# A perceiver block on one core: value products in pairs of steps, and output sums through memory

## The edit

The value products of two steps are issued together, after the scores of the odd step, and `probs` gets a seventh slot, which lies where the normalised input `xn` stood. The fold on TensorE is gone: `oT` of each pair is stored to memory, and strips of it are gathered so that each row of 128 partitions is one element of eight heads, with the four groups side by side and the row sums broadcast to 16 partitions. VectorE adds the four groups and takes reciprocals, in the loop for two of four sets and behind it for the other two, and GpSimd multiplies. The result stands turned already, so that its transposes go. The strips lie where the first down weights were loaded; those are now loaded and split later. The second expert's weights are split on GpSimd after VectorE's low part of the third normalised input rather than beside it. The score rows of the maxima are also written in another order. The core of the diff:

```diff
-PROBS = 6
+PROBS = 7
+HALF_PAIRS = PAIRS // (B * KIN)
+SUMS_AT = (172, 206)
+SCALES_AT = (164, 198, 240)
+SUM_PARTS = 4
+STORE_AT = {2 * pair + 6: (pair,) for pair in range(PAIRS - 3)}
+GATHER_AT = {21: (0, 1), 22: (2, 3), 25: (4, 5), 26: (6, 7), 30: (8, 9), 31: (10, 11)}
...
-def fold_due(step):
-    pair = step // PAIR_STEPS - 1
-    return pair if step % PAIR_STEPS == 1 and pair >= 0 else None
+def sum_due(a):
+    for n, first in enumerate(SUMS_AT):
+        part, off = divmod(a - first, 4)
+        if off == 0 and 0 <= part < SUM_PARTS:
+            return n, part
+    return None
...
-        if fold_due(s) is not None:
-            order.append(("fold", fold_due(s), 0))
-    return order + [("fold", PAIRS - 1, 0)]
+    return order
...
-            probs = of_phase("probs", [P, PROBS, UT * Q])
+            probs_main = of_phase("probs_main", [P, PROBS - 1, UT * Q])
+        def probs(g):
+            slot = g % PROBS
+            return probs_main[:, slot, :] if slot < PROBS - 1 else xn[:].rearrange("p t e -> p (t e)")
...
+        unused = xnT[:].bitcast(BF16).rearrange("p a t -> p (a t)")
+        strips = V_flat[:, 4096:4096 + 2 * FT * E].rearrange("p (s k q) -> p s k q", s=2, k=4)
+        aT = V_flat[:, 7680:8704].rearrange("p (n q) -> p n q", n=B * KIN)
...
+            def store_o(pair):
+                sp.wait_ge(oT_ready, pair + 1)
+                sp.dma_start(o_rows[pair], oT[:]).then_inc(o_out, 16)
+            def gather_o(pair):
+                n = pair // HALF_PAIRS
+                sp.wait_ge(o_out, 16 * (pair + 1))
+                if n:
+                    sp.wait_ge(aT_ready, n)
+                else:
+                    sp.wait_ge(pv_done, STEPS // 2)
+                rows = o_rows[pair].rearrange("(k r) (s q) -> r k s q", k=4, s=2)
+                for side in range(2):
+                    at = (2 * (pair % HALF_PAIRS) + side) * D
+                    sp.dma_start(strips[at:at + D, 0], rows[0:D, :, side]).then_inc(strips_in, 16)
+                    sp.dma_start(strips[at:at + D, 1],
+                                 rows[D:D + 1, :, side].broadcast_to([D, 4, Q])).then_inc(strips_in, 16)
...
                     sp.wait_ge(pv_done, STEPS // 2)
                 if 0 <= late < 2:
                     load_up(late, late)
-                if 2 <= late < 4:
-                    load_down(late - 2, late - 2)
                 if late == 4:
                     for m, w in enumerate((sq, sk, sv)):
                         sp.dma_start(self_w[:, m], w).then_inc(self_in, 16)
+                for pair in STORE_AT.get(half, ()):
+                    store_o(pair)
+                for pair in GATHER_AT.get(half, ()):
+                    gather_o(pair)
+            store_o(PAIRS - 3)
+            gather_o(PAIRS - 4)
+            gather_o(PAIRS - 3)
+            for pair in range(PAIRS - 2, PAIRS):
+                store_o(pair)
+                gather_o(pair)
+            sp.wait_ge(aT_ready, B * KIN)
+            for e in range(2):
+                load_down(e, e)
             with sp.Fori(0, NE // 2 - 1) as i:
                 for s in range(2):
                     e = sp.snap(i * 2 + (s + 2))
...
+            def scale_sums(n):
+                pool.wait_ge(strips_summed, n + 1)
+                pool.tensor_tensor(aT[:, n, :], o_sum[:, 0, :], o_sum[:, 1, :], ALU.mult).then_inc(aT_ready, 1)
...
+                if g in SCALES_AT:
+                    scale_sums(SCALES_AT.index(g))
+            scale_sums(B * KIN - 1)
...
-            pool.wait_ge(xn_ready, 3 * T)
+            pool.wait_ge(xnT_split, T)
             low_weights(0, 1)
             with pool.Fori(0, NE // 2 - 1) as i:
                 for j in range(2):
...
-            def copy_aT(first, last):
-                for t in range(first, last):
-                    act.wait_ge(aT_ps, t + 1)
-                    act.activation(aT[:, t, :], BANK[t][:, 0:E], ACT.Copy).then_inc(aT_ready, 1)
-                act.activation(probs[:, g % PROBS, c * 512:(c + 1) * 512], ring[:, TURN["scores", g, c] % RING, :],
+                act.activation(probs(g)[:, c * 512:(c + 1) * 512], ring[:, TURN["scores", g, c] % RING, :],
...
             def copy_oT(pair):
+                if pair:
+                    act.wait_ge(o_out, 16 * pair)
-
-            def store_o(pair):
-
-                turn = TURN["fold", pair, 0]
-                act.wait_ge(ring_full, turn + 1)
-                act.activation(O[:, 2 * pair:2 * pair + 2, :, :].rearrange("p n t d -> p (n t d)"),
-                               ring[:, turn % RING, 0:4 * (D + 1)], ACT.Copy).then_inc(ring_done, 1)
-            for kind, n, c in JOBS[:-1]:
+            for kind, n, c in JOBS:
-                elif kind == "fold":
-                    store_o(n)
                     exp_half(n, c)
-                    if c == 0 and done > 0 and done % PAIR_STEPS == 0:
+                    if c == 1 and done > 0 and done % PAIR_STEPS == 0:
                         copy_oT(done // PAIR_STEPS - 1)
             copy_oT(PAIRS - 1)
-            store_o(PAIRS - 1)
...
-            copy_aT(0, T // 2)
-            copy_aT(T // 2, T)
-            high_down(0, 0)
+            high_down(0, 0)
...
-            def normalise(b):
-
-                heads = slice(b * H, (b + 1) * H)
-                kept = any_kept[:, heads, :]
-                link(dve.tensor_scalar(kept, neg_max[:, heads, :], 1e38, None, ALU.is_lt))
-                dve.wait_ge(ring_done, TURN["fold", (b + 1) * H // 2 - 1, 0] + 1)
-                link(dve.tensor_tensor(norm[:, heads, :], O[:, heads, :, D], kept, ALU.mult))
-                link(dve.reciprocal(norm[:, heads, :], norm[:, heads, :]))
-                link(dve.tensor_tensor(norm[:, heads, :], norm[:, heads, :], kept, ALU.mult))
-                for t in range(2):
-                    dve.tensor_tensor(attn[:, 2 * b + t, :].rearrange("p (h d) -> p h d", h=H),
-                                      O[:, heads, t, 0:D], norm[:, heads, t:t + 1].broadcast_to([P, H, D]),
-                                      ALU.mult).then_inc(attn_ready, 1)
+            def sum_strips(n, part):
+
+                if part == 0:
+                    dve.wait_ge(strips_in, 16 * 4 * HALF_PAIRS * (n + 1))
+                    if n:
+                        dve.wait_ge(aT_ready, n)
+                    mark(dve.tensor_reduce(o_sum[:, 1, :], strips[:, 1].rearrange("p k q -> p q k"), AX, ALU.add))
+                    return
+                dve.wait_ge(dve_own, count[0])
+                if part == SUM_PARTS - 1:
+                    dve.tensor_reduce(o_sum[:, 0, :], strips[:, 0].rearrange("p k q -> p q k"), AX,
+                                      ALU.add).then_inc(strips_summed, 1)
+                    return
+                to = o_sum[:, 1, (part - 1) * P:part * P]
+                mark(dve.reciprocal(to, to))
+
+            def find_empty():
+
+                link(dve.tensor_scalar(empty[:], neg_max[:, 0, :], 1e38, None, ALU.is_lt))
+                link(dve.reciprocal(empty[:], empty[:]))
+                mark(dve.tensor_scalar(empty[:], empty[:], 0.0, None, ALU.mult))
             def add_attention(t):
                 dve.wait_ge(wo_ps, t + 1)
-                return dve.tensor_tensor(xs[:, t, :], xs[:, t, :], projected(t), ALU.add)
+                return dve.scalar_tensor_tensor(xs[:, t, :], projected(t), empty[:, t % 2:t % 2 + 1], xs[:, t, :],
+                                                ALU.add, ALU.add)
             for a in range(EARLY, STEPS):
                 maximum(a)
-            dve.wait_ge(max_ready, PAIRS)
-            normalise(0)
-            normalise(1)
-            tile_stats(0, T, add_attention)
+                if sum_due(a) is not None:
+                    n, part = sum_due(a)
+                    sum_strips(n, part)
+            find_empty()
+            for n in range(len(SUMS_AT), B * KIN):
+                for part in range(SUM_PARTS):
+                    sum_strips(n, part)
+                if n == len(SUMS_AT):
+                    tile_stats(0, T // 2, add_attention)
+            tile_stats(T // 2, T, add_attention)
             layer_norm(1)
             def copy_values(tiles):
...
-                                    probs[:, g % PROBS, k * Q:(k + 1) * Q], start=(u == 0 and side == 0),
+                                    probs(g)[:, k * Q:(k + 1) * Q], start=(u == 0 and side == 0),
-            def fold_o(pair):
-                pe.wait_ge(oT_ready, pair + 1)
-                bank = take_turn(("fold", pair, 0))
-                for k in range(4):
-                    ins = pe.matmul(bank[:, k * (D + 1):(k + 1) * (D + 1)], oT[:, k * P:(k + 1) * P], fold[:, 0:D + 1],
-                                    start=True, stop=True)
-                ins.then_inc(ring_full, 1)
...
-            def turn_attn(first, last):
-                for t in range(first, last):
-                    pe.wait_ge(attn_ready, t + 1)
-                    for a in range(KIN):
```

(51 more changed lines are left out.)

## The program it belongs to

```python
def cross(x, ctx):
    q, k, v = proj(layernorm(x), wq), proj(ctx, wk), proj(ctx, wv)   # 16 heads of 16
    scores = where(mask, einsum('nhqd,nhkd->nhqk', q, k) / 4, -inf)
    out = einsum('nhqk,nhkd->nhqd', softmax(scores), v)
    return rows(out) @ wo.T
x = x + cross(x, ctx)
x = x + self_attention(layernorm(x))      # softmax over groups of 16 rows
x = x + experts(layernorm(x))             # 8 experts, the top 2 weighted
```

## Baseline

| | before |
|---|---|
| time, median of 3 (us) | 727.29 |
| time of the profiled execution (us) | 725.35 |
| its span (us) | 723.6 |
| granted TensorE clock, mean | 0.967 |
| TensorE busy (us, share) | 677.7, 94% |
| VectorE busy | 470.1, 65% |
| ScalarE busy | 435.0, 60% |
| GpSimd busy | 431.6, 60% |

### Its profile

One profiled execution on the slowest core, in us unless ns is written; L12 is line 12 of the kernel. 1 busy time (PEld: TensorE's weight loads), 2 busy tenths in 40 slices (PEclk: granted clock), 3 DMA queues, 4 the chain that ended last, 5 costly groups with the idle time before them and its releaser, 6 DMA issues.

```text
span 723.6 us, 14624 instructions
## 1 busy us (share of the span) xinstructions
PE 677.7 (94%) x5836; PEld 445.8 (62%) x5836; DVE 470.1 (65%) x789; ACT 435.0 (60%) x786; POOL 431.6 (60%) x246
## 2 busy tenths in 40 slices
PE   5997999599999999999999999999969689999997
PEld 4896776355555555555555555555545568888887
DVE  5444466478888888888888888885033575555543
ACT  4664433267877777777777777777734244444431
POOL 4344441568878887888788888878731423333310
PEclk9998999679999999999999999999989699999999
DMA  8798974724444544363577653600002202222000
GB/s 326 249 336 218 270 209 173 117 45 72 68 75 64 81 64 83 57 89 56 88 168 122 124 92 50 92 2 1 2 0 88 87 3 91 88 85 83 0 0 30
DMA packets 29792, 71.41 MB, mean 99 GB/s; under 512 B 6433, under 2 KB 14114, under 8 KB 25506
## 3 DMA queue, kind: packets, MB, share of 16 engines
q1 hardware_dynamic: 29730, 70.55, 42.1%
HBM read 52.18 MB, written 18.35 MB: 97 GB/s over the span
## 4 chain that ended last, share of the span: by engine, by line
PE 79%; issue 8%; DVE 4%; ACT 3%; POOL 3%; DMA 2%; SPq 1%; ACTq 0%; POOLq 0%; DVEq 0%
PE ps_v L1113 19%; PE ring L1098 16%; PE ps_a L1057 10%; PE ring L1085 6%; PE ring L997 5%; PE ring L998 4%; PE ring L999 4%; PE ring L1123 2%; PE ps_a L997 2%; PE ps_a L998 2%; PE ps_a L999 2%; ACT up_high L682 2%; PE ps_v L997 2%; DVE V L960 1%; PE ps_v L999 1%
## 5 line engine op out<-in xcount | busy, mean ns | idle before, releaser
L824 DVE CUSTOM_DVE_ANT_0 xn<-ps_a,mask_bias 128x1024 bf16<-128x1024 f32 x256 | 313.3, 1225 | 96.2 <-PE ps_a L1057 93.0
L512 POOL TENSOR_TENSOR probs<-probs,mask_int 128x1024 int32<-128x1024 int32 x128 | 301.5, 2377 | 71.8 <-ACT probs L638 70.7
L638 ACT ACTIVATE probs<-ring 128x512 f32<-128x512 f32 x512 | 276.3, 596 | 73.3 <-PE ring L1098 60.1
L1113 PE MATMUL ps_v<-probs,V 128*17 128x256 f32 x2048 | 160.6, 387 | 1.1 <-POOL probs L512 1.1
L1057 PE MATMUL ps_a<-kst_late,qst 50*128 50x512 f32 x400 | 151.4, 459 | 0.0
L1098 PE MATMUL ring<-qst,kst_late 50*128 50x256 f32 x800 | 148.2, 305 | 0.0
L1098 PEld LDWEIGHTS ring<-qst,kst_late 50*128 50x128 f32 x800 | 106.9, 185 | 63.4 <-ACT probs L638 35.1
L458 POOL TENSOR_TENSOR ctx_low<-ctx_raw,ctx_high 128x1024 fp32r<-128x1024 f32 x14 | 33.9, 2419 | 56.1 <-ACT ctx_high L572 56.0
L1057 PEld LDWEIGHTS ps_a<-kst_late,qst 50*128 50x128 f32 x400 | 61.7, 190 | 4.2 <-DVE unit_max L824 2.1
L997 PE MATMUL ps_a<-xnT_high,up_high 128*128 128x512 f32 x128 | 51.9, 405 | 10.6 <-DVE V L960 8.5
L548 POOL TENSOR_TENSOR down_low<-V,down_high 128x1024 fp32r<-128x1024 f32 x8 | 19.4, 2419 | 67.3 <-ACT down_high L690 67.3
(11 more groups left out here) (178 smaller groups left out, 1020.2 us busy)
## 6 DMA issues: line engine op xcount, KB each, us to landing
kst_late<-k_parts SPq DMA_DIRECT2D x150, 128.0 KB, 4.7
k_parts<-kp_main SPq DMA_DIRECT2D x20, 512.0 KB, 3.9
ctx_raw<-ctx_in SPq DMA_DIRECT2D x16, 512.0 KB, 5.5
V<-up_w SPq DMA_DIRECT2D x8, 1024.0 KB, 4.9
k_parts<-kp_odd SPq DMA_DIRECT2D x12, 512.0 KB, 3.8
kst_first<-k_parts SPq DMA_DIRECT2D x42, 128.0 KB, 4.3
V<-down_w SPq DMA_DIRECT2D x8, 512.0 KB, 3.9
qst<-q_parts SPq DMA_DIRECT2D x96, 16.0 KB, 4.3
```

The source lines that it names most:

```text
L512: pool.tensor_tensor(tile.bitcast(I32), tile.bitcast(I32), keep, ALU.mult).then_inc(pool_masked, 1)
L638: act.activation(probs[:, g % PROBS, c * 512:(c + 1) * 512], ring[:, TURN["scores", g, c] % RING, :], ACT.Exp).then_inc(ring_done, 1)
L824: dve.tensor_tensor_reduce(unused[:, a % 2 * 1024:(a % 2 + 1) * 1024], ps_a[:, a % 2, :], mask_bias[:, t, keys * 1024:(keys + 1) * 1024], ...
L1113: ins = pe.matmul(ps_v[32 * k:32 * k + D + 1, side * Q:(side + 1) * Q], V[:, n, u * UT + k, :], probs[:, g % PROBS, k * Q:(k + 1) * Q], st ...
```

## Measured

| | before | after |
|---|---|---|
| time, median (us) | 727.19 | 774.28 |
| span of the profiled execution | 723.6 | 770.5 |
| granted TensorE clock, mean | 0.967 | 0.953 |
| from the first value product to the end of GpSimd's last mask product | 377.0 | 414.4 |
| from there to the end of the span | 198.0 | 206.2 |

What follows compares the result with a forecast made beforehand. TensorE was taken to bound the attention loop. From 727 us: 15 off for the fold, 14 off for the pairs, 8 added after the loop, 5 off for the low part, 3 added for weights: 704 us, range 688 to 722.

Steps and rivals of the forecast that it cites:

- I count half, 14 us: Attention loop: paired value steps save switches, about 29 us at most; half counted because VectorE's maxima need 1.225 us a step.
- Switches between value and score products: Attention loop: each switch costs an estimated 0.19 us into scores, about 0.13 into values; pairing saves about 29 us at most.
- The other side: Loop: four-half bursts meet three banks, pairs gain nothing; tail 15 us worse; about 728 us. Within 2% 0.21, slower 0.07.
- The fold: Attention loop: the fold's 1.00 us on TensorE goes 15 times, saving 15 us.
- The way after the loop: After the loop: 8 us lost through memory and clock, 5 back from the low part, 3 lost on weights.
- 8 for the way through memory and the clock: After the loop: last pair through memory, 17 us where 10.86 before, 6 lost; about 2 more from TensorE's lower clock.
- 5 back: Third normalised input's low part, 7.38 us on VectorE, no longer beside GpSimd's weight splits: 5 us gained.
- 3 for the weights: First expert's later down weights and the moved splits: perhaps 3 us lost.
- the 3.9 that were counted: After the loop: the last pair's store to memory takes about 3.9 us, a gather about the same.

## Looking back

### Why the prediction was wrong

704 us were predicted, and 774.28 measured.

- **The step that failed: "I count half, 14 us" as the gain of the pairs.** They lose 31 us: with value products after every step put back alone the kernel took 742.96 us instead of 774.28, and the pairs alone, put into the kernel before, took it from 727.88 to 758.91. The main cause of the slowdown is that two steps' scores in a row fill four banks in a ring of three. Before, a step's value products (0.56 us) stood between every two score halves and the next two, and the chain of waits in the loop had no ScalarE in it. In a pair, the fourth half needs the bank of the first, whose exponential starts 0.48 us after that half's first score product and takes 0.60 us. Four steps went from 5.56 to 6.14 us. With the exponentials cut to 32 of 512 columns, which leaves the order and TensorE's work alone, four steps took 5.33 us and the kernel 711.56: without the wait for ScalarE the pairs gain. A ring of four banks was not tried.
- The Trainium skill, page Perfetto Trace Analysis, section Optimization Strategy, says that the same gap repeating on the engine that should be saturated can mean too few buffers. This trace agrees: one exponential of 0.60 us stands in the chain in each pair of steps.
- **The mechanism of the gain was right and its size too large.** Switches between value and score products were put at 29 us in all. Without waits for ScalarE a pair of heads took 0.71 us less than before, 11.4 us in 16, and the whole loop 14.7 us less. The 14 us that were counted were thus, by luck, about all that there was to win: half was taken off for VectorE's maxima, but what took it was the mask product, which takes 0.46 us after scores and 0.34 after value products, and a smaller saving at the switches.
- **The other side was named and priced too low.** The sentence on bursts of four halves meeting three banks had the cause, but let the pairs only "gain nothing or lose a little", 728 us with a worse tail. Laying one burst out against an exponential of 0.60 us would have shown that there is a wait; its cost, and so the sign, stands only in the traces of the paired order.
- **The fold: right by itself, half of it beside the pairs.** 15 us were counted. With single value products a pair of heads went from 23.82 to 22.84 us without the fold, 0.98 us, which is 14.7 us for the 15 times that were counted. With the value products in pairs it went only from 25.82 to 25.34 us, 0.48 us, 7.7 us in 16: the two terms don't add.
- **Missing from the sum: the sums stop the loop.** The prediction named the sums as work for VectorE in the loop, but no wait for the strips, which are the sums gathered back from memory. VectorE takes them up between two maxima when the strips have not landed, which stops TensorE by way of the two buffers of the maxima (at the first set VectorE waited 6.4 us and TensorE 7.5). In the kernel as changed the pairs of heads around the two sets ran 15.9 us over their pace. With single value products and the sums 16 steps later the time fell from 742.96 to 729.9 us. The gathers' place behind a store was not the main cause there: issued ahead of it, they brought 740.95 us, within the noise of 742.96. They stood behind keys, queries and 1 MB of weights. In the kernel as changed their order was not tried; there the queue stood for such a store 1.6 us at the first set and 1.2 at the second.
- **The way after the loop: nearly right.** 6 us in all were expected (8 for the way through memory and the clock, 5 back, 3 for the weights), and 8.2 came. From the end of the last mask product to the reciprocal root of the second normalisation it took 19.6 us instead of 10.9, though the store landed in 2.0 us and not the 3.9 that were counted. The first expert's down weights, now split late (0.95 us on ScalarE and 2.36 on GpSimd), stand in the chain. The third input's low part gave back 2.3 us rather than 5: from its reciprocal root to the first expert product it took 8.2 us instead of 10.5. From the second of these roots to the third it took 27.2 us instead of 25.5. These parts were read from the two traces and not tried one by one.

Together: the loop's pace, (25.34 - 23.82) us times 16, is 24.3 us (32.0 lost by the pairs, 7.7 gained by the fold's going); the stops for strips 15.9; the way after the loop 8.2. That is 48.4 us, and the spans differ by 46.9; the last 1.5 us lie at the edges of the loop.

### What to carry to other kernels

TensorE had no gaps here because its order put ScalarE's delay under its own work. Before products of one kind are put together, count the buffers that the longer burst fills against the ring, and lay the reader's turn-around against what is left between the bursts. Where an engine works in order, put an operation that needs a late transfer where that transfer has landed, not just where it was issued: here everything behind it waited too.

### What the runs showed of the hardware

- A short stop costs more than itself. With the sums taken up later VectorE waited 3.1 us for strips, TensorE was idle for 3.5 us between 430 and 447 us, and worked at a granted clock of 0.50, the 1.2 GHz level, through the last 10 of them. That pair of heads took 31.78 us instead of 22.85. The Trainium skill, page TensorE: Matmul & The Clock Gate, section HAM oscillation — how this bites in real kernels, describes waits for DMA after which the engine resumes at the low clock; this trace agrees, with that 0.50.
- What a switch costs depends on what it comes from: a mask product took 0.34 us after value products and 0.46 after scores, two value steps in a row 0.99 us against twice 0.56.
